# Decoder of two layers: relayout transfers of the convolution on partitions 8 apart, and the product of keys and values kept in SBUF

**Trace summary.** The page is one execution under the profiler, slowest core; times in us unless marked ns, Lnnn a source line. Parts: engine busy times, 40 slices in busy tenths (PEclk is TensorE's granted clock), DMA queues, the critical chain, the costliest instruction groups (busy, mean ns, idle before and its releaser), DMA issues. The chain is left out here.

```text
span 5175.6 us, 124812 instructions
## 1 busy us (share of the span) xinstructions
PE 4853.4 (94%) x49200; PEld 2873.5 (56%) x49200; DVE 2856.4 (55%) x4880; ACT 1658.9 (32%) x2033; POOL 1716.9 (33%) x1428
## 2 busy tenths in 40 slices
PE   9999989989999999888878899969999999999998
PEld 4444445668887656433334466645556555555555
DVE  4243236766654345355552467656666666666665
ACT  1001014544332300134341244423433433334333
POOL 1000005545545311000002134434545455444554
PEclk9999999989999999989889999979999999999999
DMA  1000021141111233499996311135667777899996
GB/s 60 8 33 25 8 88 37 46 131 41 24 33 33 82 120 110 133 237 217 234 189 248 121 50 58 58 115 185 198 200 242 252 241 250 287 319 322 317 323 203
DMA packets 448930, 760.77 MB, mean 147 GB/s; under 512 B 120161, under 2 KB 236646, under 8 KB 440116
## 3 DMA queue, kind: packets, MB, share of 16 engines
q1 hardware_dynamic: 332544, 711.79, 42.1%
q0 software_dynamic: 36160, 43.09, 4.2%
q10 hardware_dynamic: 79988, 2.67, 1.0%
HBM read 567.78 MB, written 116.26 MB: 132 GB/s over the span
## 5 line engine op out<-in xcount | busy, mean ns | idle before, releaser
L3561 PE MATMUL ex_ps<-ex_w,ex_xT 128*32 128x256 f32 x20992 | 1170.8, 380 | 37.6 <-DVE ex_w L3462 33.9
L3561 PEld LDWEIGHTS ex_ps<-ex_w,ex_xT 128*32 128x32 f32 x20992 | 680.6, 110 | 500.8 <-DVE ex_w L3462 54.4
L3462 DVE COPY ex_w<-ex_shelf 128x4096 f32 x328 | 749.7, 2286 | 287.1 <-PE ex_ps L3561 107.4
L3519 ACT ACTIVATE ex_w<-ex_shelf 128x4096 f32 x164 | 594.1, 3623 | 685.8 <-PE ex_ps L3573 591.2
L3573 PE MATMUL ex_ps<-ex_w,ex_hT 128*32 128x256 f32 x10496 | 598.2, 380 | 4.9 <-ACT ex_w L3519 4.9
L3408 POOL DMA_INDIRECT ex_x<-moe_xn,ex_ix x328 | 546.2, 1665 | 137.4 <-issue 98.1
L3425 POOL DMA_INDIRECT out<-ex_y,ex_ix_out x164 | 329.3, 2008 | 763.3 <-DVE ex_xT L3449 318.5
L3573 PEld LDWEIGHTS ex_ps<-ex_w,ex_hT 128*32 128x32 f32 x10496 | 342.9, 110 | 230.5 <-ACT ex_w L3519 5.9
L2892 POOL TENSOR_TENSOR go_xb<-go_xr,go_bias 128x2048 f32<-128x2048 f32 x8 | 38.2, 4775 | 702.4 <-DMA go_xr<-x 637.8
L2752 PE MATMUL cv_ps<-cv_xin,cv_split 128*128 128x512 f32 x320 | 181.8, 710 | 69.4 <-ACT cv_g L2644 60.8
L634 PE MATMUL at_ps<-at_xT,at_kT 128*128 128x512 f32 (+3 forms) x640 | 239.3, 529 | 1.6 <-ACT at_kT L528 1.6
(11 more groups left out here) (364 smaller groups left out, 7877.3 us busy)
## 6 DMA issues: line engine op xcount, KB each, us to landing
ex_shelf<-L_ffn_w SPq DMA_DIRECT2D x128, 2048.0 KB
ex_shelf<-L_ffn_wo SPq DMA_DIRECT2D x64, 2048.0 KB
cv_gt<-cv_g SPq DMA_DIRECT2D x320, 128.0 KB, 3.8
cv_vt<-cv_v SPq DMA_DIRECT2D x256, 128.0 KB, 5.4
ff_x<-x SPq DMA_DIRECT2D x16, 1024.0 KB
ex_raw_x<-slot_token ACTq DMA_DIRECT2D x656, 0.5 KB
at_low<-x SPq DMA_DIRECT2D x8, 1024.0 KB
x<-at_acc SPq DMA_DIRECT2D x8, 1024.0 KB, 4.2
```

Of the source, the lines that this page charges most:

```text
L3462: dve.tensor_copy(w_s[n][:, :], pick(shelf[n], buf)).then_inc(w_set[n].sem, 1)
L3519: act.activation(w_s[2][:, :], pick(shelf[2], buf), ACT.Copy).then_inc(w_set[2].sem, 1)
L3561: mm = pe.matmul(ps[r * LANES:(r + 1) * LANES, which, hh * FL:(hh + 1) * FL], xT[:, p % 2, k, hh * LANES:(hh + 1) * LANES], wu[which][:, k ...
```

**Starting point.**

| what | before |
|---|---|
| median of 3 runs | 5187.03 us |
| profiled execution, its own time | 5177.65 us |
| its span in the trace | 5175.6 us |
| granted TensorE clock, mean | 0.969 |
| TensorE / VectorE / ScalarE / GpSimd busy | 94% / 55% / 32% / 33% |
| convolution stage: first split product to the end of the last join | 2161.15 to 2730.17 us |
| first spectrum product of the stage | 2176.71 us |
| DMA over the whole span | 760.77 MB, mean 147 GB/s |

**Reference program.**

```python
def _L1_attn_ref(u, Wq, bq, Wk, bk, Wv, bv, k_kernel, k_D, ssm_kernel, D, Wo, bo):
    Lseq = u.shape[1]
    fft_size = 2 * u.shape[1]
    q = jnp.einsum('blh,dh->bdl', u, Wq) + bq[None, :, None]
    k = jnp.einsum('blh,dh->bdl', u, Wk) + bk[None, :, None]
    v = jnp.einsum('blh,dh->bdl', u, Wv) + bv[None, :, None]
    k_f = jnp.fft.rfft(k, n=fft_size)                      # first convolution
    shift_k = jnp.fft.irfft(jnp.fft.rfft(k_kernel, n=fft_size)[None] * k_f, n=fft_size)[..., :Lseq]
    k = shift_k + k_D[None, :, None] * k
    kv = k * v                                             # product of keys and values
    y = jnp.fft.irfft(jnp.fft.rfft(kv, n=fft_size) * jnp.fft.rfft(ssm_kernel, n=fft_size)[None], n=fft_size)[..., :Lseq]
    y = (y + kv * D[None, :, None]) * q                    # second convolution, gate
    return jnp.einsum('blh,oh->blo', jnp.swapaxes(y, 1, 2), Wo) + bo
```

**Patch.** The relayout transfers between 16 partitions and all 128 take partitions 8 apart (`PLACE[r]`, `PLACE[r]` + 8, ...) where they took 16 neighbours, and the columns of the split and the rows of the join table, computed on the host, are permuted to match. The buffer `vb` has four slots, one for each segment, where it had three. The product of keys and values stays in its slot and is the second convolution's input; its store to `conv_kv` and its load from there are gone. The two `xin` buffers hold the 12 inputs that are still loaded.

```diff
+UN = 8
+PLACE = (0, 4, 1, 5, 2, 6, 3, 7)
...
+    by_row = np.arange(P).reshape(UN, P // UN)[np.argsort(PLACE)].T.reshape(P)
+    split = split.reshape(P, 2, P)[:, :, by_row]
+    join = join.reshape(2, P, P)[:, by_row]
...
+    SEGS = 2 * B
+    slot_of = [None if b is None else 2 * b + s for _, _, b, s in steps]
+    loaded = [n for n in range(NST) if not is_seg[n] or steps[n][1] == 0]
+    load_of = {n: i for i, n in enumerate(loaded)}
...
-        vb = st.sb("vb", [P, 3, UN, CW])
+        vb = st.sb("vb", [P, SEGS, UN, CW])
...
-                else:
-                    e = seg_of[n] - 4
-                    sp.wait_ge(stored[e % 3], 16 * (e // 3 + 1))
-                    st.plain(sp)
-                    src = seg_rows(kv_d, n)
-                sp.dma_start(xin[:, n % 2], src).then_inc(x_in[n % 2], 16)
+                src = half_rows((kkT, ssT)[conv], hh) if b is None else seg_rows(k_in, n)
+                sp.dma_start(xin[:, l % 2], src).then_inc(x_in[l % 2], 16)
...
-                for r in range(8):
-                    sp.dma_start(gt[:, n % 2, 8 * q + r, :], g1[16 * r:16 * r + 16, q]).then_inc(gt_in[n % 2][q], 16)
+                for r in range(UN):
+                    sp.dma_start(gt[:, n % 2, UN * q + r, :], g1[PLACE[r]:P:UN, q]).then_inc(gt_in[n % 2][q], 16)
...
-                    sp.dma_start(vt[16 * r:16 * r + 16, e % 2, q // 2], v1[:, q % 2, a, :]).then_inc(vt_in[e % 2][q], 16)
+                    sp.dma_start(vt[PLACE[r]:P:UN, e % 2, q // 2], v1[:, q % 2, a, :]).then_inc(vt_in[e % 2][q], 16)
...
-                dst = kv_d if steps[n][1] == 0 else y_out
-                sp.dma_start(seg_rows(dst, n), vb[:, e % 3]).then_inc(stored[e % 3], 16)
+                sp.dma_start(seg_rows(y_out, n), vb[:, slot_of[n]]).then_inc(stored[slot_of[n]], 16)
...
-                    if q == 3 and n and is_seg[n - 1]:
+                    if q == 3 and n and is_seg[n - 1] and steps[n - 1][1]:
                         store(n - 1)
...
+                        elif n in load_of:
+                            pe.wait_ge(x_in[load_of[n] % 2], 16 * (load_of[n] // 2 + 1))
                         else:
-                            pe.wait_ge(tapped, hat_of[n] + 1)
-                    rows = xin[:, n % 2, 2 * (u % 4):2 * (u % 4) + 2, :].rearrange("p i d -> p (i d)")
+                            pe.wait_ge(*taken(unit_at["join", n - SEGS - 1, 3]))
+                    here = xin[:, load_of[n] % 2] if n in load_of else vb[:, slot_of[n]]
+                    rows = here[:, 2 * (u % 4):2 * (u % 4) + 2, :].rearrange("p i d -> p (i d)")
```

More of the change, by code:

```diff
@@ L2413, in transform_tables @@
     f = np.float32
+    by_row = np.arange(P).reshape(UN, P // UN)[np.argsort(PLACE)].T.reshape(P)
+    split = split.reshape(P, 2, P)[:, :, by_row]
+    join = join.reshape(2, P, P)[:, by_row]
     return (split.reshape(P, 2 * P).astype(f), fwd.reshape(P, RES * RT).astype(f),
-            inv.reshape(P, RES * RT).astype(f), join.reshape(2, P, P).transpose(1, 0, 2).reshape(P, 2 * P).astype(f))
-UN = 8
+            inv.reshape(P, RES * RT).astype(f), join.transpose(1, 0, 2).reshape(P, 2 * P).astype(f))
 def half_rows(v, hh, first=0):
@@ L2451, in open_conv, with stage_conv @@
     return st
-def stage_conv(nc, st, k_in, v_in, kv_d, y_out, kkT, ssT):
+def stage_conv(nc, st, k_in, v_in, y_out, kkT, ssT):
     NH = D // CW
@@ L2467, in stage_conv @@
     step_of = [n for n in range(NST) if is_seg[n]]
+    SEGS = 2 * B
+    half_of = [hh for hh, _, _, _ in steps]
+    slot_of = [None if b is None else 2 * b + s for _, _, b, s in steps]
+    loaded = [n for n in range(NST) if not is_seg[n] or steps[n][1] == 0]
+    load_of = {n: i for i, n in enumerate(loaded)}
     split, fwd, inv, join, gain, xin = st.split, st.fwd, st.inv, st.join, st.gain, st.xin
@@ L2481, in stage_conv @@
         vt = st.sb("vt", [P, 2, 2, UN, CW])
-        v_in_s = [st.sem(f"v_in{p}") for p in range(3)]
-        stored = [st.sem(f"stored{p}") for p in range(3)]
+        v_in_s = [st.sem(f"v_in{p}") for p in range(SEGS)]
+        stored = [st.sem(f"stored{p}") for p in range(SEGS)]
         tapped = st.sem("tapped")
@@ L2559, in _, with load_x, load_v @@
         def _(sp):
-            def load_x(n):
+            def load_x(l):
+                n = loaded[l]
                 hh, conv, b, s = steps[n]
-                if n >= 2:
-                    sp.wait_ge(aux_mm, unit_at["split", n - 2, 7] + 1)
+                if l >= 2:
+                    sp.wait_ge(aux_mm, unit_at["split", loaded[l - 2], 7] + 1)
                     st.plain(sp)
[L2565 to L2568, removed]
-                else:
-                    e = seg_of[n] - 4
-                    sp.wait_ge(stored[e % 3], 16 * (e // 3 + 1))
-                    st.plain(sp)
-                    src = seg_rows(kv_d, n)
-                sp.dma_start(xin[:, n % 2], src).then_inc(x_in[n % 2], 16)
[L2576 to L2579, removed]
-                    st.plain(sp)
-                sp.dma_start(vb[:, e % 3], seg_rows(v_in, n)).then_inc(v_in_s[e % 3], 16)
+                src = half_rows((kkT, ssT)[conv], hh) if b is None else seg_rows(k_in, n)
+                sp.dma_start(xin[:, l % 2], src).then_inc(x_in[l % 2], 16)
+            def load_v(n):
+                if half_of[n]:
+                    sp.wait_ge(stored[slot_of[n]], 16 * half_of[n])
+                    st.plain(sp)
+                sp.dma_start(vb[:, slot_of[n]], seg_rows(v_in, n)).then_inc(v_in_s[slot_of[n]], 16)
             def spread(n, q):
@@ L2602, in gather @@
                     r = 4 * (q % 2) + a
-                    sp.dma_start(vt[16 * r:16 * r + 16, e % 2, q // 2], v1[:, q % 2, a, :]).then_inc(vt_in[e % 2][q], 16)
+                    sp.dma_start(vt[PLACE[r]:P:UN, e % 2, q // 2], v1[:, q % 2, a, :]).then_inc(vt_in[e % 2][q], 16)
             def store(n):
-                e = seg_of[n]
                 sp.wait_ge(*taken(unit_at["join", n, 3]))
                 st.plain(sp)
-                dst = kv_d if steps[n][1] == 0 else y_out
-                sp.dma_start(seg_rows(dst, n), vb[:, e % 3]).then_inc(stored[e % 3], 16)
+                sp.dma_start(seg_rows(y_out, n), vb[:, slot_of[n]]).then_inc(stored[slot_of[n]], 16)
             spread(0, 0)
@@ L2619, in _ @@
                         load_v(n)
-                    if q == 0 and n + 2 < NST and n == 0:
+                    if q == 0 and n == 0:
                         load_x(2)
-                    if q == 2 and n + 3 < NST:
-                        load_x(n + 3)
+                    if q == 2 and n + 1 in load_of and load_of[n + 1] + 2 < len(loaded):
+                        load_x(load_of[n + 1] + 2)
                     if q < 2 and n + 1 < NST:
                         spread(n + 1, q)
-                    if q == 3 and n and is_seg[n - 1]:
+                    if q == 3 and n and is_seg[n - 1] and steps[n - 1][1]:
                         store(n - 1)
-            last = sum(is_seg)
-            for p in range(3):
-                sp.wait_ge(stored[p], 16 * len(range(p, last, 3)))
+            for p in range(SEGS):
+                sp.wait_ge(stored[p], 16 * NH)
         @block.scalar
@@ L2645, in take @@
                 else:
[L2646 to L2649, removed]
+                    act.activation(vb[:, slot_of[n], 2 * u:2 * u + 2, :].rearrange("p i d -> p (i d)"), bank, ACT.Copy).then_inc(aux_act, 1)
             for a in range(8):
@@ L2684, in tap @@
                 hh, conv, _, _ = steps[n]
-                dve.wait_ge(x_in[n % 2], 16 * (n // 2 + 1))
-                dve.tensor_tensor(xin[0:1, n % 2, 0, :], xin[0:1, n % 2, 0, :], gain[0:1, hh, conv, :], ALU.add).then_inc(tapped, 1)
+                l = load_of[n]
+                dve.wait_ge(x_in[l % 2], 16 * (l // 2 + 1))
+                dve.tensor_tensor(xin[0:1, l % 2, 0, :], xin[0:1, l % 2, 0, :], gain[0:1, hh, conv, :], ALU.add).then_inc(tapped, 1)
             def point(n, q):
@@ L2719, in take @@
                 _, n, u = units[a]
-                e = seg_of[n]
                 dve.wait_ge(aux_mm, a + 1)
                 if u == 0:
-                    dve.wait_ge(v_in_s[e % 3], 16 * sum(1 for i in range(e % 3, e + 1, 3) if steps[step_of[i]][1] == 0))
-                o = vb[:, e % 3, 2 * u:2 * u + 2, :].rearrange("p i d -> p (i d)")
+                    dve.wait_ge(v_in_s[slot_of[n]], 16 * (half_of[n] + 1))
+                o = vb[:, slot_of[n], 2 * u:2 * u + 2, :].rearrange("p i d -> p (i d)")
                 dve.tensor_tensor(o, ps[:, a % 2, :], o, ALU.mult).then_inc(aux_dve, 1)
@@ L2746, in aux @@
                     if u == 0:
-                        if is_seg[n]:
-                            pe.wait_ge(x_in[n % 2], 16 * (n // 2 + 1))
-                        else:
-                            pe.wait_ge(tapped, hat_of[n] + 1)
-                    rows = xin[:, n % 2, 2 * (u % 4):2 * (u % 4) + 2, :].rearrange("p i d -> p (i d)")
+                        if not is_seg[n]:
```

(11 more changed lines are left out.)

**After the run.** The edit saved 1.6% of the run time.

The changed kernel takes 5098.98 us (median of 4 runs, 5094.72 to 5101.57) beside 5186.44 us for the kernel before (4 runs). The ratio is 0.9838, with a 95% interval of 0.9824 to 0.9851: 1.6% faster, 84 us by the ratio. The profiled executions have spans of 5175.6 and 5092.6 us, 83.0 us apart.

What follows compares the result with a forecast made beforehand. The prediction took transfers to bound the convolution, then the engines at about 493 us for the stage, 76 us saved; discounted to 65 us off 5187, this gave 5122 us, range 5095 to 5160 us.

Steps and rivals of the forecast that it cites:

- The transfers set the pace in the convolution: Convolution stage, 569 us: DMA engines busy 1.05 and 0.96 of the time, TensorE 80.6%, so transfers set the pace.
- Removing 16.8 MB saves 70 to 88 us of transfer time: Convolution: dropping the product's store and load removes 14% of about 122 MB, 70 to 88 us at 239 and 191 GB/s.
- The relayout transfers land somewhat earlier: Convolution's relayout: same bytes and transfer count, spread partitions; each lands somewhat earlier than 3.9 and 5.4 us, not later.
- The engines then become the limit, near 493 us for the stage: Convolution: 80 slots of 5.71 us give 457 us, plus about 16 and 20 us at the ends; 76 us saved.
- 65 us off of the 76 that the bound allows: Convolution: some slots stay longer because the issuing queue is nearly full, so 65 us come off 5187 us.
- The queue that issues the transfers is nearly as full as the engines: Convolution's issuing queue: nearly as full, with 32 relayout transfers in a step, so some slots will stay longer.
- The way to end slower: Convolution's relayout: spread transfers slower by 1 us on each of 160 waited-for groups, about 5230 us; chance of slower 0.03.

**Why the prediction was right in the time and wrong in where it came from.**

The main cause of the measured 84 us (ratio 0.9838): the relayout transfers between 16 partitions and all 128 are quicker when their 16 partitions are 8 apart than when they are neighbours. With that part alone the kernel went from 1 to 0.9890 (57 us less), and the same 88,848 packets and 118.5 MB took 434 us of engine time where they had taken 545 us. (Engine time is the share of the 16 transfer engines' time that the packets of SyncE's queue took, times the length of the convolution stage.) Keeping the product of keys and values in SBUF did next to nothing alone (0.9991, interval up to 1.0002), and 27 us on top of the spread.

Point by point:

- *The transfers set the pace in the convolution.* Right: that stage fell from 569.0 to 490.8 us in the profiled executions, 78.2 of the 83.0 us between them. They set it through the landing of the second relayout: ScalarE, which may not overwrite what it reads before it has landed, waited 149.7 us for it before and 57.3 us after.
- *Removing 16.8 MB saves 70 to 88 us of transfer time, by the 239 and 191 GB/s of the busy stretches, and this is where the gain comes from.* This is the step that failed. Removing them alone cut the engine time from 545 to 505 us, 40 us, and the kernel by about 5 us. The price was taken from a mean rate over a mixture, and that rate was low because of the relayout's packets and not of those that were removed. The removed ones took 2.4 us of engine time for each MB (40 us for 16.8 MB), all packets of the kernel before 4.6 us (545 us for 118.5 MB). It also took a DMA share of 0.96 for a queue of bytes, where the same bytes fit in 434 us of engine time once the 16 partitions were spread.
- *The relayout transfers land somewhat earlier.* The direction was right, and the term was given no time of its own. Their median landing fell from 3.9 to 2.6 us and from 5.4 to 3.3 us. With no other change the spread was worth 57 us, and with the product kept 79 us (0.9991 to 0.9838). It is the largest part of the gain.
- *The engines then become the limit, near 493 us for the stage.* The stage came to 490.8 us. The bound, 80 slots (20 steps of four) of 5.71 us from one spectrum product to the next and 36 us at the two ends, was a good one but not strict: the first segment after each kernel spectrum takes 18 us for its step, and the others of after 23 to 29 us, around the 22.8 us of four undisturbed slots.
- *65 us off of the 76 that the bound allows, since some slots stay longer.* 84 us came off, 78.2 of them by the profiled executions in the stage; the discount was too large. What TensorE's clock gives back isn't named in the prediction, though its undisturbed slot has it in (the granted clock there was 1.00): the same 5184 matmuls of the stage took 466.7 us of TensorE at a mean granted clock of 0.88, and 439.4 us at 0.95. These 27.3 us are a third of the stage's gain.
- *The queue that issues the transfers is nearly as full as the engines.* It is. In the kernel after, its issues sum to 393 us of the stage's 490.8 us, and its pauses of over 1 us to 35 us. With the first relayout alone put back on neighbours its issues sum to 427 us, and the stage was 41 us longer although the second relayout landed no later (median 3.1 us for 3.3). How much of that is the queue and how much the transfer engines stays open.
- *The way to end slower: each spread transfer slower by 1 us, on 160 groups.* It went the other way: the quickest landing of the two relayouts fell from 3.1 and 3.3 us to 2.3 us. The code issues 104 groups, 40 of eight transfers and 64 of four, and 160 us more, less the 70 to 88 us of traffic, would be 5259 to 5277 us and not the 5230 us forecast for this way.

So the time fell within the forecast range because the total was bounded by the engines' 493 us, which doesn't ask which part frees the transfers. In part that was luck: the part for which the gain was forecast, by itself, left the kernel at 5170.6 us, outside the range of 5095 to 5160 us, and the part that freed the transfers had no price. The split between the two was wrong by far.

Why do spread partitions help? The runs show three things. With 16 partitions 2 apart within 32 in place of 8 apart over all 128, the kernel keeps 83% of the spread's gain (0.9864 beside 0.9838). With each transfer 8 apart but four successive ones on adjacent offsets it loses 0.43 points (0.9881), 22 us. And the second relayout, which writes 16 partitions, must be spread before spreading the first, which reads 16, pays: with the second alone on neighbours the kernel took 5172.0 us, with the first alone 5138.2 us. That they read or write isn't shown to be the reason, as the two also differ in their place in the queue and in who waits for them.

The Trainium skill's page "SBUF — State Buffer", section "Door 1: The DMA port swizzle", says that four neighbouring partitions, with the four that lie 32 further, share one of 16 DMA ports: 16 neighbours reach 4 ports, and by its rule 16 partitions 8 apart, or 2 apart within a block of 32, reach 8. The order of the three layouts agrees (ratios 0.9991, 0.9838 and 0.9864, all with the product kept); that ports are the reason is argued from it, as no trace shows a port. From its figures of 104 GB/s for 4 ports and 189 GB/s for 8, for transfers of 1 MiB, my estimate is 1.26 and 0.69 us for 128 KB, 0.6 us quicker; the quickest landings fell by 0.8 and 1.0 us, and the measurement decides. The same page says in its section "Can I just issue two DMAs to hit both halves?" that two transfers issued at once on different halves gained only 6% over a single one. The gain from the order of successive transfers is small here too: 22 us of the kernel, and 403 us of engine time against 388 us, 4%.

**What to carry to other kernels.**

When DMA engines look full, take their time (share times length) and ask which transfers hold it, before pricing some of them by the mean rate: a small test that changes the layout and not the bytes separates the two. Try a transfer with 16 partitions on one side with these spread (8 apart was best here, every second one kept 83% of it), and successive transfers alternating between distant ones; here permuted tables from the host were all that it took. Two remedies don't simply add up: keeping the product was worth about 5 us alone and 27 us with the relayout spread, so judge the second with the first in place. And watch the issuing queue: in the end its issues took 393 of the stage's 490.8 us.

**What the runs showed of the hardware that was not expected.**

- A queue's share of 95.8% over 569 us held no more work than one of 84.3% over 515 us: 88,848 packets and 118.5 MB in both, and only the partitions of the relayout differed. The DMA share of a stretch can pass 1: it was 1.05 from 2200 to 2300 us of the kernel before.
- The issue of a transfer that reads 16 neighbouring partitions took 678 ns on the queue, and of one that reads 16 partitions 8 apart 600 ns, 2 apart 601 ns (medians of 320). The write side showed nothing of the kind, 608 and 602 ns (medians of 256).
- The gain of the two relayouts' spread isn't a sum. With the product kept and only the relayout that writes 16 partitions spread, engine time was 426 us; with only the one that reads 16 spread 518 us; with both 388 us; with neither 505 us. The quickest landing fell alike for both, from 3.1 us (read) and 3.3 us (written) to 2.3 us.
